# Orders, engine assignments and banks of an eight-core audio tower remade, and its bias loaded second

## The chip, the cores and the metric

One Trainium2 chip, all eight cores, each with its own eighth of the batch: 16 of 128 sequences per core, no traffic between the cores. The metric is device time in microseconds of the slowest core, taken as the median over several runs.

## The reference

```python
# per sequence: x is [250, 256]
xp = x.reshape(B, T // 2, 2, C)                                  # T // 2 = 125 tokens
fused = einsum('btkc,ock->bto', xp, conv_w) + conv_b
h = layernorm(gelu(layernorm(fused, g1, b1) + mean(xp, axis=2)), g2, b2)
a = layernorm(h)
h = h + softmax(mask(a @ qk @ a.T / sqrt(C))) @ a @ ov
n = layernorm(h)
# BitNet feed-forward: activations to 8 bits by row, weights to {-1, 0, 1} by their mean
gate = silu(bitlinear(n, w_gate)); up = bitlinear(n, w_up)       # 256 -> 1024
h = h + bitlinear(gate * up, w_down)                             # 1024 -> 256
```

## The kernel before

A core's 16 sequences are eight pairs. A sequence has 125 tokens, which lie on the partitions. Conv, skip, attention and the quantization of its output are done pair by pair (steps named `conv:p`, `turn_h:p` and so on, p from 0 to 7, or by sequence, i from 0 to 15, as in `norm_3:i`). The feed-forward goes by sequence: `make_gate:i` and `make_up:i` on TensorE fill two PSUM tensors (L1140), `silu:i` on ScalarE (L627) reads the one, `times_up:i` on VectorE (L953) multiplies by the other, `u_max:i` (L958), `u_top:i`, `u_inv:i` and `u_scale:i` find the row's quantization step, `u_round:i` (L488) and `u_int:i` (L494 on GpSimd, L633 on ScalarE) make the bf16 integers, a transposing DMA `turn_u:i` turns them, and `down:i` on TensorE (L1161) multiplies them. `ffn_scale:i` and `add_ffn:i` add the result to the rows, which are stored.

Before that, for a pair: statistics (`stats_k`, `moments_k`, L735 to L741), `var_eps_k` and the power `rstd_k` (L416, always GpSimd), `shift_k` (L769), and the normalization (`norm_k`, L544 on ScalarE), for the four layer norms k = 1, 2, a, 3. Layer norm 2 is done in one of three ways: `norm_2` with `h_scale` and `h_shift` (L429 and L434 on GpSimd), or `scale_2` and `h_finish` on VectorE (L830, L839), or for pair 2 and 7 with sums by ScalarE (`gelu_sum`, `square_2` L539) and `scale_2` (L825). `sum_x:p` (L718) adds the two halves of the input for the skip. The output of attention is normalized, and `q_max`, `q_top`, `q_inv`, `q_scale` (L925), `q_round` (L463) and `q_int` (L470 on GpSimd, L619 on ScalarE) quantize it; `turn_q:p` is its transposing DMA.

What sets the order is written out by hand as five lists of steps, one for each engine (`TENSOR_ORDER` to `SYNC_ORDER`). An engine does its list strictly in order: a step that waits holds up all that stands behind it on that engine. In which list a step stands is also its engine. In `TENSOR_ORDER` the number behind the slash is the step's PSUM bank, one of four, and a step waits until the last user of that bank has been read. The inputs are loaded by SyncE in the order of the tuple `LOADS`, one queue.

```python
def done(stage, n):
    name = ENGINE_OF[stage, n]
    steps = ORDERS[name]
    return finished[stage, name], sum(s == stage for s, _ in steps[:steps.index((stage, n)) + 1])
```

Of the kernel before, what the change touches and what calls it, by code (L numbers as in the profile page):

```python
# [1218 lines left out]
```

## Time and profile before

| | |
|---|---|
| median of 3 runs | 176.67 us (175.93 to 176.98) |
| the profiled execution | 176.45 us, slowest core's span 174.2 us |
| spans of the eight cores | 170.6 to 174.2 us |
| busy: TensorE, VectorE, ScalarE, GpSimd | 81%, 80%, 60%, 70% of the span |
| mean granted TensorE clock by core | 0.933 to 0.958 |
| chain that ended last | PE 24%, POOL 23%, DVE 22%, issue 15% |

In the profile PE is TensorE's matmuls and PEld its weight loads, DVE is VectorE, ACT ScalarE, POOL GpSimd, SP SyncE. The chain that ended last is followed back from the last instruction, at each step to what released it; "issue" is time in which the engine waited for nothing that the profile shows. No engine has a third of it, so no one engine bounds the whole kernel.

### The profile page before, as it was taken

What the parts mean: (1) busy time and instruction counts of PE and PEld (TensorE: products, weight loads), DVE (VectorE), ACT (ScalarE), POOL (GpSimd) and SP (SyncE); (2) the same over time, 40 slices, a digit from 0 to 9 for tenths busy, and PEclk for the clock granted to TensorE, in tenths of its full rate; (3) what the DMA queues carried; (4) which work ended last, traced back from release to release, by engine and by line L of the source; (5) the groups of instructions that cost most, each with busy time, mean ns of one, the idle gap of its engine ahead of it and who ended that gap; (6) DMA issues with size and microseconds to landing.
All of it is one profiled execution on the core that took longest, in us unless ns stands there. A gap on an engine that the chain in (4) does not pass through costs nothing.

```text
span 174.2 us, 2892 instructions; the slowest of 8 cores (170.6 to 174.2 us)
## 1 busy us (share of the span) xinstructions
PE 141.4 (81%) x790; PEld 110.6 (64%) x790; DVE 138.8 (80%) x360; ACT 105.0 (60%) x194; POOL 121.2 (70%) x203
## 2 busy tenths in 40 slices
...
GB/s 85 271 270 369 321 298 294 108 0 0 0 4 2 2 2 0 0 6 28 0 30 0 0 36 0 30 66 0 80 127 4 57 169 82 102 214 196 178 126 169
DMA packets 25465, 16.22 MB, mean 93 GB/s; under 512 B 21957, under 2 KB 22655, under 8 KB 25066
## 3 DMA queue, kind: packets, MB, share of 16 engines
...
## 4 chain that ended last, share of the span: by engine, by line
PE 24%; POOL 23%; DVE 22%; issue 15%; DMA 1%; ACT 1%; DVEq 0%; POOLq 0%; ACTq 0%
PE ring L1161 8%; POOL u L494 6%; PE up_ps L1140 5%; PE gate_ps L1140 5%; PE ring L1079 4%; DVE stats L735 4%; DVE zx L718 4%; POOL u L488 3%; POOL rstd L416 3%; DVE statsa L735 2%; POOL hT_lo L443 2%; DVE rows L803 2%; POOL q L470 2%; POOL rstda L416 2%; DVE rows L839 2%
## 5 line engine op out<-in xcount | busy, mean ns | idle before, releaser
L1048 PE MATMUL ring<-conv_sb,xT 128*125 128x256 f32 x128 | 34.7, 418 | 3.6 <-DMA xT<-in_x_turned 3.5
L1048 PEld LDWEIGHTS ring<-conv_sb,xT 128*125 128x125 f32 x128 | 24.9, 205 | 8.9 <-DMA xT<-in_x_turned 3.8
L416 POOL TENSOR_TENSOR rstd<-var_eps,neg_half 125x2 f32<-125x2 f32 x24 | 18.6, 818 | 8.9 <-DVE var_eps L758 8.0
L1140 PE MATMUL up_ps<-w_tern,qT 128*125 128x512 bf16 x64 | 18.4, 413 | 7.1 <-issue 7.0
L1161 PE MATMUL ring<-w_tern,uT 128*125 128x256 bf16 x128 | 18.4, 299 | 6.3 <-issue 6.2
L1161 PEld LDWEIGHTS ring<-w_tern,uT 128*125 128x125 bf16 x128 | 16.6, 154 | 9.1 <-issue 8.4
L953 DVE TENSOR_TENSOR u<-u,up_ps 125x1024 f32<-125x1024 f32 x16 | 19.3, 1208 | 1.4 <-PE up_ps L1140 0.9
L627 ACT ACTIVATE u<-gate_ps,step_gate 125x1024 f32<-125x1024 f32 x16 | 17.8, 1112 | 3.4 <-PE gate_ps L1140 2.5
L958 DVE TENSOR_REDUCE u_max<-u 125x1 f32<-125x1024 f32 x16 | 19.2, 1208 | 0.0
L1140 PE MATMUL gate_ps<-w_tern,qT 128*125 128x512 bf16 x64 | 17.4, 396 | 1.3 <-issue 1.2
L488 POOL TENSOR_SCALAR u<-u,u_scale 125x1024 f32<-125x1024 f32 x15 | 16.8, 1120 | 0.6
L1140 PEld LDWEIGHTS up_ps<-w_tern,qT 128*125 128x125 bf16 x64 | 8.6, 147 | 13.3 <-issue 10.5
L528 ACT ACTIVATE rows<-rows 125x512 f32<-125x512 f32 x6 | 3.8, 628 | 19.7 <-DVE rows L803 19.7
L544 ACT ACTIVATE n<-rows,shift,rstd 125x256 f32<-125x256 f32 x16 | 8.7, 593 | 10.5 <-DVE shift L769 10.5
L494 POOL TENSOR_SCALAR u<-u 125x1024 bf16<-125x1024 f32 x5 | 13.9, 2778 | 0.0
L411 POOL TENSOR_TENSOR var_eps<-mv,eps 125x2 f32<-125x2 f32 x16 | 3.8, 235 | 12.2 <-DVE mv L741 12.0
L1140 PEld LDWEIGHTS gate_ps<-w_tern,qT 128*125 128x125 bf16 x64 | 8.6, 142 | 5.7 <-issue 2.9
L443 POOL TENSOR_TENSOR hT_lo<-hT,hT_hi 128x500 fp32r<-128x500 f32 x8 | 10.1, 1265 | 2.3 <-DVE hT_hi L856 1.4
L633 ACT ACTIVATE u<-u 125x1024 bf16<-125x1024 f32 x10 | 10.6, 1055 | 1.8 <-POOL u L488 1.8
L735 DVE BATCH_NORM_STATS2 stats<-rows 125x6 f32<-125x256 f32 x28 | 10.9, 411 | 0.3 <-POOL rows L448 0.3
L718 DVE SCALAR_TENSOR_TENSOR zx<-xT,b_cols 128x250 f32<-128x250 f32 x16 | 11.0, 734 | 0.0
L544 ACT ACTIVATE hn<-rows,shifta,rstda 125x256 f32<-125x256 f32 x16 | 8.9, 593 | 2.9 <-DVE shifta L769 2.9
(128 smaller groups left out, 373.3 us busy)
## 6 DMA issues: line engine op xcount, KB each, us to landing
xT<-in_x_turned SPq DMA_DIRECT2D x7, 500.0 KB, 10.5
...
```

What stands on the lines that cost most here:

```text
L416: pool.tensor_tensor(rstd[k][0:T, pair(p)], var_eps[k][0:T, pair(p)], neg_half[0:T, :], ALU.pow).then_inc(signal(f"rstd_{k}", p), 1)
L488: pool.tensor_scalar(values, values, u_scale[0:T, i:i + 1], ROUNDER, ALU.mult, ALU.add).then_inc(signal("u_round", i), 1)
L494: pool.tensor_scalar(u16[0:T, i % U16_BUFS, :], u[0:T, i % U_BUFS, :], -ROUNDER, None, ALU.add).then_inc(signal("u_int", i), 1)
L544: act.activation(dst, src, ACT.Identity, bias=shift[k][0:T, i:i + 1], scale=rstd[k][0:T, i:i + 1]).then_inc(signal(f"norm_{k}", i), 1)
L627: act.activation(u[0:T, i % U_BUFS, :], gate_ps[0:T, :], ACT.Silu, scale=step_gate[0:T, i:i + 1]).then_inc(signal("silu", i), 1)
L718: last = dve.scalar_tensor_tensor(out=zx[:, p % ZX_BUFS, :, c, :], in0=xT[:, pair(p), c, :], scalar=b1_cols[:, c:c + 1], in1=xT[:, pair(p) ...
L735: dve.bn_stats(stats[k][0:T, i, :], src).then_inc(signal(f"stats_{k}", i), 1)
L953: dve.tensor_tensor(u[0:T, i % U_BUFS, :], u[0:T, i % U_BUFS, :], up_ps[0:T, :], ALU.mult).then_inc(signal("times_up", i), 1)
L958: dve.tensor_reduce(u_max[0:T, i:i + 1], u[0:T, i % U_BUFS, :], AX_X, ALU.max, apply_absolute_value=True).then_inc(signal("u_max", i), 1)
L1048: pe.matmul(dst, xT[:, PAIR * p + n, j, :], conv_sb[:, j, :], start=(j == 0), stop=False)
L1140: last = pe.matmul(dst[0:T, hh * FH:(hh + 1) * FH], qT[:, p % Q_BUFS, (i % PAIR) * CC + c, 0:T], wT[:, c, hh * FH:(hh + 1) * FH], start=(c ...
L1161: last = pe.matmul(dst[0:T, 0:C], uT[:, i % UT_BUFS, j, 0:T], wdT[:, j, :], start=(j == 0), stop=(j == FC - 1))
```

## The change

`LOADS` has `bias` second, ahead of the first sequence's input; it was fifth. A GpSimd form of `q_scale` is new. All five lists are written anew, with new banks. The arithmetic steps and their number stay, as do all buffers.

```diff
 SCALAR_ORDER = """
-    gelu:0 gelu:1 attn_hi:1 attn_hi:0 weight_abs:0 norm_2:3 norm_2:2 norm_a:1 norm_a:0 weight_abs:1 gelu_sum:5
+    attn_hi:1 gelu:0 attn_hi:0 gelu:1 weight_abs:0 norm_2:2 gelu_sum:5 norm_a:0 norm_a:1 norm_2:3 gelu_sum:4
...
-LOADS = ("conv_w0", "first_xT0", "conv_w1", "first_xT1", "bias", "xT1", "b1", "ln1", "xT2", "ln2", "qk", "ov",
+LOADS = ("conv_w0", "bias", "first_xT0", "conv_w1", "first_xT1", "xT1", "b1", "ln1", "xT2", "ln2", "qk", "ov",
          "xT3", "xT4", "w_raw0", "w_raw1", "w_raw2", "xT5", "xT6", "xT7")
...
+            def q_scale_of(p):
+                pool.wait_ge(*done("q_inv", p))
+                pool.tensor_scalar(q_scale[0:T, pair(p)], q_inv[0:T, pair(p)], QUANT_TOP, None,
+                                   ALU.mult).then_inc(signal("q_scale", p), 1)
...
-                     "shift_2": shift_2}
+                     "shift_2": shift_2, "q_scale": q_scale_of}
```

Steps that change their engine:

| from | to | steps |
|---|---|---|
| GpSimd | ScalarE | `u_int` 0, 3, 5, 12; `q_int` 0, 1 |
| GpSimd | VectorE | `q_int:2`; `h_scale` 3, 4; `h_shift:1`; `u_scale` 0, 7, 13; `down_step` 0, 2, 12, 15; `var_eps_1:7`, `var_eps_2:5`, `var_eps_a:0` |
| VectorE | GpSimd | `q_scale` 0, 1, 4, 5, 6, 7; `down_step:6`; `var_eps_1` 0, 2; `var_eps_2` 2, 4 |
| ScalarE | VectorE | `norm_3` 6, 10, 11; `q_int:5`; `copy_hT:7`; `copy_pT:1` |
| VectorE | ScalarE | `hT_hi:4` |

The order on the engines is shown at three places. The first is VectorE where the feed-forward of sequence 0 starts. Before, with the two L825 (`scale_2:15` and `scale_2:14` of the pair that ScalarE sums) ahead of the first L953 (`times_up:0`):

```order
L825 SCALAR_TENSOR_TENSOR rows<-rows,neg_mean,vec 125x256
L830 SCALAR_TENSOR_TENSOR rows<-rows,mv,vec 125x256
L916 TENSOR_SCALAR q_top<-q_max 125x2
L830 SCALAR_TENSOR_TENSOR rows<-rows,mv,vec 125x256
L921 RECIPROCAL q_inv<-q_top 125x2
L825 SCALAR_TENSOR_TENSOR rows<-rows,neg_mean,vec 125x256
L925 TENSOR_SCALAR q_scale<-q_inv 125x2
L740 BN_AGGR mv<-stats 125x2
L741 BN_AGGR mv<-stats 125x2
L953 TENSOR_TENSOR u<-u,up_ps 125x1024
```

In the changed kernel the rows around `times_up:2` (L959), with those same two steps (now L831):

```order
L959 TENSOR_TENSOR u<-u,up_ps 125x1024
L952 TENSOR_SCALAR q<-n 125x512
L904 RECIPROCAL p_inv<-p_sum 125x2
L831 SCALAR_TENSOR_TENSOR rows<-rows,neg_mean,vec 125x256
L922 TENSOR_SCALAR q_top<-q_max 125x2
L831 SCALAR_TENSOR_TENSOR rows<-rows,neg_mean,vec 125x256
```

The two steps that wait for ScalarE's `square_2` stood ahead of `times_up:0` and now stand behind `times_up:2`. The row L952 is `q_int:2`, which was GpSimd's.

The second place is GpSimd in the middle of the kernel, from a `u_round` (L488, now L494) on. Before:

```order
L488 TENSOR_SCALAR u<-u,u_scale 125x1024
L463 TENSOR_SCALAR n<-n,q_scale 125x256
L470 TENSOR_SCALAR q<-n 125x512
L443 TENSOR_TENSOR hT_lo<-hT,hT_hi 128x500
L494 TENSOR_SCALAR u<-u 125x1024
L456 TENSOR_TENSOR step_gate<-q_top,w_step 125x2
```

Now (L500 is `u_int`, L476 `q_int`):

```order
L476 TENSOR_SCALAR q<-n 125x512
L412 TENSOR_TENSOR var_eps<-mv,eps 125x2
L417 TENSOR_TENSOR rstd<-var_eps,neg_half 125x2
L494 TENSOR_SCALAR u<-u,u_scale 125x1024
L500 TENSOR_SCALAR u<-u 125x1024
L444 TENSOR_TENSOR hT_lo<-hT,hT_hi 128x500
L483 TENSOR_TENSOR u_scale<-u_inv,step_quant 125x1 x2
```

L500 stands here only once in the whole list, for `u_int:1`, where L494 stood five times; L476 once, where L470 stood four times.

The third place is ScalarE around the last of the attention's `exp` (L595, now L601) and the `silu` (L627, now L633). Before:

```order
L595 ACT_TABLE_LOAD
L595 ACTIVATE probs,p_sum<-ring,neg_max 125x125
L544 ACTIVATE n<-rows,shift,rstd 125x256 x2
L580 ACTIVATE aT<-ring 128x500
L595 ACTIVATE probs,p_sum<-ring,neg_max 125x125 x3
```

Now:

```order
L601 ACT_TABLE_LOAD
L601 ACTIVATE probs,p_sum<-ring,neg_max 125x125 x4
L580 CAST hT_hi<-hT 128x500
L594 COPY v_sb<-ring 125x512
L609 COPY pT<-ring 125x250 x2
L550 ACTIVATE n<-rows,shift,rstd 125x256 x2
L633 ACT_TABLE_LOAD
L633 ACTIVATE u<-gate_ps,step_gate 125x1024
L586 ACTIVATE aT<-ring 128x500
L639 ACTIVATE u<-u 125x1024
L625 ACTIVATE q<-n 125x512
L601 ACT_TABLE_LOAD
```

A `silu` now stands between two groups of `exp`, so the table is changed there and back again; and at the start an `attn_hi` cast stands ahead of the first `gelu`, with a table load between them. ScalarE's list holds 11 table loads, and held 8.

## Rows read from the trace of the kernel before

**Rows 1.** The page, first part: busy time of each engine (share of span), instructions.

```profile
PE 141.4 (81%) x790; PEld 110.6 (64%) x790; DVE 138.8 (80%) x360; ACT 105.0 (60%) x194; POOL 121.2 (70%) x203
```

**Rows 2.** Windows of 10 us: busy time per engine, granted clock, DMA share, GB/s.

```profile
core 7: us, PE busy (x) PEld busy (x) DVE busy (x) ACT busy (x) POOL busy (x), PEclk, DMA share, GB/s
40.00:50.00 10.00, 7.83 (x53) 6.97 (x52) 9.80 (x30) 7.05 (x13) 8.54 (x12) 0.94 0.00 0
...
90.00:100.00 10.00, 5.40 (x20) 3.77 (x19) 8.12 (x20) 4.02 (x9) 5.67 (x12) 0.66 0.01 1
...
110.00:120.00 10.00, 8.63 (x60) 6.98 (x59) 8.98 (x23) 8.76 (x19) 9.82 (x17) 1.00 0.22 42
120.00:130.00 10.00, 8.97 (x60) 7.33 (x59) 6.55 (x26) 6.05 (x12) 9.92 (x12) 1.00 0.35 66
```

**Rows 3.** Waits of VectorE, who for whom: us in total, times, longest.

```profile
DVE rows L825 <- ACT xT L539: 5.1, 1, 5.1
DVE shift L769 <- POOL rstd L416: 5.0, 3, 3.0
```

**Rows 4.** Timeline of VectorE and GpSimd at 31 us: start, duration, instruction.

```profile
31.28 1.27 POOL L429 TENSOR_TENSOR rows<-rows,vec 125x512 f32<-125x512 f32 x1
31.34 2.88 DVE L718 SCALAR_TENSOR_TENSOR zx<-xT,b_cols 128x250 f32<-128x250 f32 x2
...
32.63 1.32 POOL L434 TENSOR_TENSOR rows<-rows,vec 125x512 f32<-125x512 f32 x1
```

**Rows 5.** Groups of instructions by form: count, busy us, mean ns, idle before.

```profile
L718 DVE SCALAR_TENSOR_TENSOR zx<-xT,b_cols 128x250 f32<-128x250 f32 x16 | 11.0, 734 | 0.0
...
L839 DVE SCALAR_TENSOR_TENSOR rows<-rows,rstd,vec 125x256 f32<-125x256 f32 x8 | 5.0, 666 | 0.0
...
L769 DVE SCALAR_TENSOR_TENSOR shifta<-mva,rstda 125x2 f32<-125x2 f32 x8 | 4.2, 531 | 0.5 <-POOL rstda L416 0.5
...
L769 DVE SCALAR_TENSOR_TENSOR shift<-mv,rstd 125x2 f32<-125x2 f32 x11 | 4.0, 360 | 5.0 <-POOL rstd L416 5.0
```

**Rows 6.** Two of those groups by line: duration ns min/median/max, first and last start.

```profile
L718 DVE SCALAR_TENSOR_TENSOR zx<-xT,b_cols x16: 447/474/1481, 16.2 to 61.1; 128x250 f32<-128x250 f32 x16
...
L769 DVE SCALAR_TENSOR_TENSOR shifta<-mva,rstda x8: 146/258/1268, 30.7 to 108.6; 125x2 f32<-125x2 f32 x8
```

**Rows 7.** Groups by form again: the prices of the steps that move.

```profile
L953 DVE TENSOR_TENSOR u<-u,up_ps 125x1024 f32<-125x1024 f32 x16 | 19.3, 1208 | 1.9 <-ACT u L627 1.1 <-PE up_ps L1140 0.8
...
L494 POOL TENSOR_SCALAR u<-u 125x1024 bf16<-125x1024 f32 x5 | 13.9, 2778 | 0.0
...
L633 ACT ACTIVATE u<-u 125x1024 bf16<-125x1024 f32 x10 | 10.6, 1056 | 2.4 <-POOL u L488 2.4
...
L544 ACT ACTIVATE n<-rows,shift,rstd 125x256 f32<-125x256 f32 x16 | 8.7, 592 | 10.5 <-DVE shift L769 10.5
...
L470 POOL TENSOR_SCALAR q<-n 125x512 bf16<-125x512 f32 x4 | 6.7, 1684 | 0.4
...
L429 POOL TENSOR_TENSOR rows<-rows,vec 125x512 f32<-125x512 f32 x4 | 5.1, 1281 | 0.0
...
L595 ACT ACT_TABLE_LOAD x3 | 3.8, 1283 | 0.1
...
L990 DVE TENSOR_SCALAR u<-u 125x1024 bf16<-125x1024 f32 x1 | 1.1, 1099 | 0.0
```

**Rows 8.** Timeline of all engines from 89 to 97 us.

```profile
89.64 1.14 ACT L627 ACTIVATE u<-gate_ps,step_gate 125x1024 f32<-125x1024 f32 x1
...
91.88 0.48 DVE L825 SCALAR_TENSOR_TENSOR rows<-rows,neg_mean,vec 125x256 f32<-125x256 f32 x1 [5.14 <-ACT xT L539]
...
95.12 1.94 PE L1140 MATMUL up_ps<-w_tern,qT 128*125 128x512 bf16 x4 [4.60 <-issue]
```

**Rows 9.** Timeline of the start: core 7, then core 2's bias matmul.

```profile
2.60 0.56 SPq L308 DMA_DIRECT2D bias_c<-in_bias  x1
...
8.11 3.54 PE L1048 MATMUL ring<-conv_sb,xT 128*125 128x256 f32 x8 [4.20 <-DMA xT<-in_x_turned]
...
11.05 0.38 PE L1051 MATMUL ring<-bias_rows,bias_ones 64*125 64x256 f32 x1 [0.49 <-DVE bias_rows L666]
```

More of the change, by code:

```diff
@@ new lines @@
+    add_att:7 stats_3:7 add_att:6 stats_2:12 stats_3:6 stats_2:13 moments_3:3 moments_2:6 stats_3:4 shift_a:5
+    moments_3:2 scale_2:13 times_up:0 u_max:0 scale_2:12 shift_3:3 h_finish:6 shift_3:2 stats_a:13 stats_a:12
+    u_top:0 moments_a:6 neg_max:4 times_up:1 q_max:2 u_max:1 u_inv:0 q_top:2 norm_3:6 shift_a:6 q_inv:2 u_top:1
+    q_scale:2 q_max:3 times_up:2 q_int:2 inv_sum:4 scale_2:14 q_top:3 scale_2:15 q_inv:3 q_scale:3 h_finish:7
+    u_scale:0 stats_a:14 u_inv:1 u_max:2 stats_a:15 times_up:3 add_att:8 moments_a:7 neg_max:5 u_max:3 shift_a:7
@@ L87 @@
+    add_ffn:15
 """
 SCALAR_ORDER = """
[L89 to L93 removed]
@@ L94 @@
-    norm_a:11 copy_aT:3 norm_a:8 att_scale:5 att_scale:4 norm_a:10 norm_a:9 exp:7 exp:6 copy_v:3 copy_hT:4 gelu:6
-    gelu_sum:15 norm_3:4 norm_3:5 gelu_sum:14 silu:0 copy_hT:5 copy_aT:4 hT_hi:5 silu:1 square_2:14 square_2:15
-    norm_3:7 norm_3:6 silu:2 exp:9 exp:8 copy_aT:5 silu:3 norm_a:13 norm_a:12 copy_v:4 copy_pT:4 silu:4 copy_hT:6
-    hT_hi:6 norm_a:14 norm_a:15 silu:5 copy_hT:7 hT_hi:7 copy_v:5 copy_aT:6 silu:6 exp:11 norm_3:9 norm_3:8
-    copy_aT:7 exp:10 exp:12 exp:13 copy_pT:5 copy_v:6 u_int:2 copy_pT:6 q_int:4 exp:15 exp:14 silu:7 norm_3:10
@@ new lines @@
+    copy_hT:0 hT_hi:0 square_2:5 square_2:4 gelu:3 weight_abs:1 weight_abs:2 norm_2:5 norm_2:4 norm_a:3 norm_a:2
+    gelu:4 norm_2:6 norm_2:7 copy_hT:1 hT_hi:1 copy_aT:0 gelu:5 exp:1 exp:0 copy_aT:1 norm_a:5 copy_v:0 norm_2:9
+    norm_2:8 copy_pT:0 norm_a:4 exp:3 exp:2 copy_v:1 norm_a:7 att_scale:1 norm_a:6 att_scale:0 copy_hT:2 hT_hi:2
+    copy_hT:3 hT_hi:3 copy_aT:2 norm_3:0 norm_3:1 copy_aT:3 norm_3:3 norm_3:2 exp:4 norm_a:8 exp:5 norm_a:9
+    copy_v:2 copy_v:3 copy_pT:2 q_int:0 copy_hT:4 exp:7 exp:6 att_scale:5 att_scale:4 hT_hi:4 gelu:6 gelu_sum:15
@@ new lines @@
+    gelu_sum:14 silu:0 norm_a:10 copy_aT:4 q_int:1 norm_a:11 square_2:15 silu:1 square_2:14 copy_hT:5 norm_3:4
+    norm_3:5 hT_hi:5 silu:2 norm_3:7 exp:9 exp:8 norm_a:13 copy_aT:5 copy_v:4 norm_a:12 silu:3 copy_hT:6 copy_pT:4
+    hT_hi:6 silu:4 copy_v:5 u_int:0 silu:5 norm_a:14 norm_a:15 copy_aT:6 exp:10 exp:11 exp:12 exp:13 hT_hi:7
+    copy_v:6 copy_pT:5 copy_pT:6 norm_3:8 norm_3:9 silu:6 copy_aT:7 u_int:2 q_int:4 exp:15 exp:14 silu:7 copy_pT:7
+    u_int:3 copy_v:7 silu:8 u_int:4 att_scale:15 att_scale:14 norm_3:12 norm_3:13 ffn_scale:1 silu:9 ffn_scale:2
```

132 lines of the change are left out of this document (61 added, 71 removed).

## The prediction

> **What bounds the kernel now.** The page's first part is read first: VectorE is busy for 138.8 us, TensorE for 141.4, GpSimd for 121.2, ScalarE for 105.0 [rows 1]. TensorE's figure is nearest to the span of 174.2 us, but the chain that ended last gives no engine more than a quarter, so the bound changes by stage. The windows show how. From 40 to 50 us VectorE has 9.80 of 10 us, and so it is in most windows from 20 to 80 us: the front (layer norms and attention of the first pairs) goes at VectorE's pace. From 110 to 130 us GpSimd has 9.82 and 9.92 of 10 us while VectorE has 8.98 and then 6.55: there VectorE waits for GpSimd. From 90 to 100 us nobody is full, TensorE has 5.40, and its granted clock is 0.66, so that part of this window ran at the lower of its two levels: something holds everybody up [rows 2]. After 140 us VectorE is near full again, then comes a tail of the last transposes and `down` products.
>
> The list of waits then names two holes in VectorE's work: 5.1 us once, before a `scale_2` that needs ScalarE's `square_2`, and 5.0 us in three waits for GpSimd's `rstd` [rows 3]. And VectorE's busy time is itself not all work. At 31.34 us two `sum_x` instructions take 2.88 us together, while GpSimd runs `h_scale` and `h_shift` from 31.28 to 33.95 us [rows 4]; alone the same instruction takes 0.47 us (the median) and at worst 1.48 [rows 6]. So an operation of the one engine stretches one of the other when both want the port that they share.
>
> **The change, part by part.** The sum is made against the profiled execution, 176.45 us (span 174.2 and 2.2 around it). The median of the runs is 176.67, 0.2 more, and 0.2 is added at the end.
>
> *Bias second.* Its DMA keeps SyncE's queue 0.56 us, and is now ahead of the first sequence's input, for which TensorE waits until 8.11 us. So conv starts up to 0.56 us later. What it buys is the bias ready earlier; on core 2 the first bias matmul waited 0.49 us for it, on the profiled core it did not wait [rows 9]. Bounds: -0.5 and +0.56. I take **+0.4**, since the slow core is the one that does not wait.
>
> *Work that moves on to VectorE.* A price per element comes from the 1024-element product, 1.21 us, or 1.18 ns each, and from the bf16 conversion, 1.10 us [rows 7]. Three steps of 512 elements with two inputs (`h_scale` twice, `h_shift` once) are 3 x 0.60 = 1.8; two `q_int` 2 x 0.55 = 1.1; three `norm_3` 3 x 0.4 = 1.2; `copy_hT` of 500 elements 0.6 and `copy_pT` of 250 0.4; less one `hT_hi` of 500, 0.6. Of the tiny steps three more `u_scale` and three more `down_step` come, six `q_scale` and one `var_eps` go: -1 x 0.15 (the shortest `shift` [rows 6]). Together 4.4, say **+4.5** (3.5 with nothing for the copies, 5.5 if the norms cost as much as on ScalarE, 0.59 [rows 7]). VectorE is nearly full in the front and in the end, so I hide none of it.
>
> *Work that leaves GpSimd.* Four `u_int` at 2.78 us, three `q_int` at 1.68 and three layer-norm steps at 1.28 are 11.1 + 5.0 + 3.8 = 20 us [rows 7], a sixth of its 121.2. Where GpSimd is full, 110 to 130 us, two of these `u_int` stood. VectorE's three waits for `rstd`, 5.0 us, are that backlog. Bounds: 0 and -5.0. I take **-4.0**.
>
> *The hole at 86.7 to 91.9 us.* VectorE's list had `scale_2:14` and `scale_2:15` ahead of `times_up:0`. These wait for `square_2`, which on ScalarE stands behind `silu:1` (89.64 us), which needs `make_gate:1`. TensorE in turn had `make_up:1` waiting for `times_up:0`, and stood for 4.60 us until 95.12, and then ran its first four matmuls in 1.94 us at the lower clock [rows 8]. In the new order `times_up:0` to `times_up:2` come first, and `square_2` has ended long before `scale_2` asks. The hole should be gone; next in line is `silu:0` itself, which then sets when VectorE may multiply. Bounds: 0 (the hole opens elsewhere) and -7 (5.1 and the slow matmuls behind it). I take **-4.0**.
>
> *The shared port.* What VectorE lost to it: `sum_x` 16 x (0.73 - 0.47) = 4.2 us, the two `shift` groups 8 x (0.53 - 0.15) + 11 x (0.36 - 0.15) = 5.3, `h_finish` 8 x (0.67 - 0.47) = 1.6 [rows 5, 6], 11 us in all. GpSimd has a sixth less to run, which by share alone would give back 1.8 us; an order that keeps large steps of the two apart can give back more. Bounds: 0 and -8. I take **-4.0**.
> The Trainium skill says in "SBUF — State Buffer", section "SBUF: two separate sides", that the pair of ports is an exclusive lock: a VectorE operation in a two-port mode or with two SBUF inputs, or a GpSimd operation, has it for the whole instruction and the other blocks. By that rule the trace agrees in rows 4, where each `sum_x` takes the remainder of a GpSimd step on top of its own time. The rule speaks against a part of the change: `h_scale` and `h_shift` have two SBUF inputs, so they now lock GpSimd out from VectorE's side.
>
> *ScalarE.* It takes four `u_int` at 1.06 us, one `q_int` net and one `hT_hi`, some 5.4 us, and gives up three norms at 0.59 and two copies, 2.7. New are three table loads at 1.28 us [rows 7]: one at the start, where ScalarE waits for VectorE anyway, and two between `exp` and `silu` in the stretch in which ScalarE has 8.76 and 6.05 us of 10 [rows 2]. Bounds: 0 and +4.0. I take **+1.3**, one load on the path.
>
> *New waits.* Five new lists make holes of their own; the old ones left two that count. Bounds: 0 and +5. I take **+1.9**, less than half of the larger old one.
>
> Sum: 176.45 + 0.4 + 4.5 - 4.0 - 4.0 - 4.0 + 1.3 + 1.9 = 172.55, and 0.2 for the median: **172.8 us**, 2.2% less. The tail (last `u_int`, its transpose, the last `down`, `add_ffn`, store) has the same steps as before, so I change nothing there.
>
> **Rivals.**
> A. *VectorE pays.* It is the engine with the least slack, and the change gives it 4.5 us. If the hole at 87 us only moves to where VectorE next waits for `silu` or `q_int`, and the new two-input steps lock GpSimd out as often as its steps locked out VectorE, only the backlog shrinks: 176.65 + 0.4 + 4.5 - 3.0 = 178.6 us, slower. It decides from the point where stretch and holes together shrink by less than the 4.9 us added. For it: 9.80 of 10 us in the front [rows 2]. Against: two holes of 5 us whose cause is seen in the order [rows 3, 8].
> B. *ScalarE takes the bound in the middle.* From 110 to 130 us it has 14.8 of 20 us. Two `u_int` (2.1) and two table loads (2.6) bring it to 19.5 [rows 2, 7], as full as GpSimd was, and the -4.0 for the backlog is not seen: 172.8 + 4.0 = 176.8 us, no change.
> C. *The port was the main loss.* If the order leaves next to none of the 11 us, and both holes go whole: 176.65 + 0.4 + 4.5 - 10 - 5.1 - 5.0 + 1.3 = 162.8 us. The rule of the Trainium skill quoted above would allow it, as it leaves no loss where the two never overlap. Against: with GpSimd still busy for 101 us and VectorE for over 130 of some 165, overlaps of steps that want the port can't all be avoided.
> D. *The change doesn't do what it says.* The orders are exact lists and the moved steps are seen in them, so the work surely moves; that the port gets no relief is rival A.
>
> **How the numbers follow.** The forecast 0.53, A 0.25, B 0.14, C 0.08. The forecast's terms by their nearer bounds give 168 to 176. The range **168.0 to 179.0** takes in A and B, and leaves out C and the far end of A. A measurement of this kernel can tell about 0.5% from no change, 0.9 us. Faster: the forecast nearly whole (0.52), C (0.08) and a little of B: **0.62**. Same: most of B and an edge of the others: **0.13**. Slower: A and a little of B: **0.25**.
>
> **What would show each step.** Bias: the first L1048 starts up to 0.6 us later and no bias matmul waits. The hole: no VectorE wait over 2 us for `square_2`, and no stretch after 80 us with a granted clock of 0.66 before the tail. GpSimd: busy 101 us, and VectorE's waits for `rstd` under 2 us. Port: `sum_x` under a mean of 0.62 us, `shift` under 0.3. VectorE: busy near 139 (4.5 more work, 4 less stretch). ScalarE: 11 table loads, busy 111 to 112. The prediction is wrong if the stretch stays at 11 us or more, if VectorE has a new wait of over 3 us after 80 us, or if ScalarE is full from 100 to 130 us and GpSimd waits for it.

## The result and the profile after

The changed kernel takes 160.32 us (median; 159.43 to 160.92), the kernel before 176.31 beside it: a ratio of 0.9085, 95% interval 0.9031 to 0.9140, so 16 us less. The forecast was 172.8, its range from 168.0. The profiled execution took 160.24 us, its slowest core's span is 158.2, and all eight lie between 155.6 and 158.2. Some executions of a kernel fall into a slower state of the chip, with a lower clock on one die, and all times and ratios here are of the others.

The page of the changed kernel, its first part and its clock slices, answers to [rows 1]:

```profile
PE 137.9 (87%) x790; PEld 108.2 (68%) x790; DVE 133.0 (84%) x368; ACT 109.7 (69%) x198; POOL 104.0 (66%) x194
...
PEclk9999999999999999999999999999999999789967
```

VectorE has more steps (368 for 360) and is busy for 5.8 us less. Its idle time fell from 174.2 - 138.8 = 35.4 us to 158.2 - 133.0 = 25.2 us, so 10.2 less. These two make the 16.0 us of span. The granted clock is at its higher level in every window of 10 us up to 130 us. From 136 to 140 us, ahead of the tail, it was 0.57, so most of that stretch ran at the lower level (window of core 5):

```profile
136.00:140.00 4.00, 4.00 (x16) 2.96 (x16) 0.89 (x1) 2.38 (x4) 1.29 (x3) 0.57 0.66 147
```

VectorE's longer waits in the kernel before, beside those of [rows 3]:

```profile
DVE bias_hi L660 <- DMA bias_c<-in_bias: 6.2, 1, 6.2
DVE rows L996 <- PE ring L1161: 5.5, 3, 3.2
...
DVE stats L735 <- PE ring L1051: 4.4, 2, 3.5
...
DVE u L953 <- PE up_ps L1140: 0.8, 1, 0.8
```

And in the changed kernel:

```profile
DVE stats L741 <- PE ring L1057: 6.9, 2, 6.0
DVE u L959 <- PE up_ps L1146: 3.9, 2, 3.5
DVE rows L1002 <- PE ring L1167: 3.5, 3, 1.8
DVE bias_hi L666 <- DMA bias_c<-in_bias: 2.2, 1, 2.2
...
DVE statsa L741 <- POOL rows L435: 0.8, 1, 0.8
```

The 5.1 us for `square_2` and the 5.0 us for `rstd` are gone. That they equal the idle time saved is chance, because other waits changed too. At the start the waits for the bias and for conv fell together from 10.6 to 9.1 us, and in the tail those for `down` fell from 5.5 to 3.5. Against that stands one new wait: near the end of the feed-forward VectorE stood for `make_up`.

```profile
140.42 1.22 DVE L959 TENSOR_TENSOR u<-u,up_ps 125x1024 f32<-125x1024 f32 x1 [3.54 <-PE up_ps L1146]
```

TensorE had waited 2.0 us for a transposing DMA just before, busy for 0.14 of the 2 us from 134 to 136, and then ran at the lower clock shown above. The wait is 3.5 us on this core and 3.6 on core 2, and under 2 us on the other six. Where VectorE begins to multiply, against [rows 8] (timeline):

```profile
77.95 1.12 ACT L633 ACTIVATE u<-gate_ps,step_gate 125x1024 f32<-125x1024 f32 x1
...
79.10 1.22 DVE L959 TENSOR_TENSOR u<-u,up_ps 125x1024 f32<-125x1024 f32 x1 [0.34 <-ACT u L633]
```

`times_up:0` now follows `silu:0` at once. The groups by form that answer to [rows 5], and the new VectorE steps:

```profile
L724 DVE SCALAR_TENSOR_TENSOR zx<-xT,b_cols 128x250 f32<-128x250 f32 x16 | 8.9, 599 | 0.0
...
L845 DVE SCALAR_TENSOR_TENSOR rows<-rows,rstd,vec 125x256 f32<-125x256 f32 x8 | 3.7, 500 | 0.0
...
L775 DVE SCALAR_TENSOR_TENSOR shift<-mv,rstd 125x2 f32<-125x2 f32 x11 | 2.1, 187 | 0.0
...
L817 DVE TENSOR_TENSOR rows<-rows,vec 125x512 f32<-125x512 f32 x2 | 1.4, 678 | 0.0
...
L782 DVE TENSOR_SCALAR n<-rows,mv,rstd 125x256 f32<-125x256 f32 x3 | 1.2, 397 | 0.0
L775 DVE SCALAR_TENSOR_TENSOR shifta<-mva,rstda 125x2 f32<-125x2 f32 x8 | 1.2, 151 | 0.0
```

The means fell from 734, 666, 360 and 531 ns to 599, 500, 187 and 151. Count times the fall gives 2.2 + 1.3 + 1.9 + 3.0 = 8.4 us; the same over all forms that both kernels have gives 10.4. The count difference and the new forms give 4.9 us of moved work, for which the forecast had 4.5.

By place (windows of the slowest core; the row of before, core 7, then that of after, core 5):

```profile
14.20:87.20 73.00, 64.99 (x369) 52.67 (x370) 69.80 (x201) 45.38 (x95) 50.09 (x70) 0.98 0.26 81
```

```profile
12.66:78.00 65.34, 62.54 (x356) 49.95 (x357) 61.95 (x198) 44.56 (x94) 44.95 (x67) 1.00 0.28 94
```

From VectorE's first statistics to `silu:0` it is 7.7 us less, nearly all of it VectorE's busy time (69.80 to 61.95), with 201 and 198 instructions. From `silu:0` to `times_up:0` it is 5.4 us less (6.57 to 1.15). From there to `times_up:15` it is the same 65 us: VectorE is busy for 3.1 us more (60.0 for 56.9) and idle for 3.3 less (4.8 for 8.1), and most of what is left idle is the new wait. The tail is 1.2 us less and the start 1.5. The cores of one run differ by more than that in when VectorE begins its statistics (12.1 to 14.2 us before, 12.5 to 14.0 now), so the 1.5 us are no part of the change's effect.

### The profile page after: what moved, and what is told of

Its sections match the earlier page's. It is cut to its first block, busy times and chain, and to the rows that moved or that the text cites. A ratio compares the mean times of both kernels' runs of the same rounds, so it can differ in the third digit from the quotient of the medians.

```text
span 158.2 us, 2893 instructions; the slowest of 8 cores (155.6 to 158.2 us)
## 1 busy us (share of the span) xinstructions
PE 137.9 (87%) x790; PEld 108.2 (68%) x790; DVE 133.0 (84%) x368; ACT 109.7 (69%) x198; POOL 104.0 (66%) x194
## 4 chain that ended last, share of the span: by engine, by line
PE 46%; DVE 18%; issue 12%; ACT 11%; DMA 7%; SPq 2%; POOL 1%; ACTq 0%; DVEq 0%; POOLq 0%
PE ring L1054 13%; PE ring L1085 8%; PE ring L1167 7%; DMA qT<-q 4%; PE gate_ps L1146 4%; PE up_ps L1146 3%; DMA xT<-in_x_turned 3%; DVE stats L741 2%; PE ring L1137 2%; PE ring L1077 2%; PE ring L1119 2%; PE ring L1057 2%; ACT hn L550 2%; DVE zx L724 2%; DVE u L959 2%
## 5 line engine op out<-in xcount | busy, mean ns | idle before, releaser
L1054 PE MATMUL ring<-conv_sb,xT 128*125 128x256 f32 x128 | 33.4, 405 | 3.0 <-DMA xT<-in_x_turned 2.3
L1054 PEld LDWEIGHTS ring<-conv_sb,xT 128*125 128x125 f32 x128 | 23.6, 196 | 8.3 <-DMA xT<-in_x_turned 2.6
L417 POOL TENSOR_TENSOR rstd<-var_eps,neg_half 125x2 f32<-125x2 f32 x24 | 19.7, 824 | 7.1 <-DVE var_eps L764 6.5
L959 DVE TENSOR_TENSOR u<-u,up_ps 125x1024 f32<-125x1024 f32 x16 | 19.4, 1215 | 4.6 <-PE up_ps L1146 3.9
L633 ACT ACTIVATE u<-gate_ps,step_gate 125x1024 f32<-125x1024 f32 x16 | 17.9, 1116 | 3.7 <-PE gate_ps L1146 3.7
L1146 PE MATMUL up_ps<-w_tern,qT 128*125 128x512 bf16 x64 | 16.8, 384 | 3.1 <-issue 3.0
L494 POOL TENSOR_SCALAR u<-u,u_scale 125x1024 f32<-125x1024 f32 x15 | 16.7, 1119 | 0.8 <-DVE u_scale L979 0.4
L639 ACT ACTIVATE u<-u 125x1024 bf16<-125x1024 f32 x14 | 14.7, 1060 | 1.3 <-POOL u L494 1.3
L1146 PEld LDWEIGHTS gate_ps<-w_tern,qT 128*125 128x125 bf16 x64 | 8.1, 139 | 8.5 <-issue 5.6
L741 DVE BATCH_NORM_STATS2 stats<-ring 125x6 f32<-125x256 f32 x16 | 6.3, 421 | 6.9 <-PE ring L1057 6.9
L444 POOL TENSOR_TENSOR hT_lo<-hT,hT_hi 128x500 fp32r<-128x500 f32 x8 | 10.4, 1300 | 1.0 <-ACT hT_hi L580 0.9
L505 POOL TENSOR_TENSOR rows<-ffn,rows 125x256 f32<-125x256 f32 x10 | 7.6, 770 | 4.5 <-ACT ffn L647 4.5
L469 POOL TENSOR_SCALAR n<-n,q_scale 125x256 f32<-125x256 f32 x16 | 7.7, 489 | 3.6 <-DVE q_scale L931 3.1
```

The lines of the kernel that those rows point to most:

```text
L417: pool.tensor_tensor(rstd[k][0:T, pair(p)], var_eps[k][0:T, pair(p)], neg_half[0:T, :], ALU.pow).then_inc(signal(f"rstd_{k}", p), 1)
L494: pool.tensor_scalar(values, values, u_scale[0:T, i:i + 1], ROUNDER, ALU.mult, ALU.add).then_inc(signal("u_round", i), 1)
L633: act.activation(u[0:T, i % U_BUFS, :], gate_ps[0:T, :], ACT.Silu, scale=step_gate[0:T, i:i + 1]).then_inc(signal("silu", i), 1)
L639: act.activation(u16[0:T, i % U16_BUFS, :], u[0:T, i % U_BUFS, :], ACT.Copy, bias=-ROUNDER).then_inc(signal("u_int", i), 1)
L741: dve.bn_stats(stats[k][0:T, i, :], src).then_inc(signal(f"stats_{k}", i), 1)
L959: dve.tensor_tensor(u[0:T, i % U_BUFS, :], u[0:T, i % U_BUFS, :], up_ps[0:T, :], ALU.mult).then_inc(signal("times_up", i), 1)
```

## The experiments

Ratios are to the kernel before, run beside. Order lists are shown by the steps that move, their neighbours around them.

**1. The front of the new lists, the rest of the old.** Every engine has the new order up to where `times_up:0` stands, and behind it the old one, with `scale_2:14` and `scale_2:15` still ahead.

```diff
 VECTOR_ORDER
-    bias_parts:0 bias_rest:0 stats_1:0 stats_1:1 moments_1:0 scale_1:0 var_eps_1:0 scale_1:1
+    bias_parts:0 bias_rest:0 stats_1:1 sum_x:0 stats_1:0 sum_x:1 moments_1:0 scale_1:0
...
     q_max:2 scale_2:14 q_top:2 scale_2:12 q_inv:2 scale_2:15 q_scale:2 times_up:0 h_finish:6
```

> All steps up to the first times_up stand as in the changed kernel (orders, engines, banks, bias second), the rest as in the kernel before. Theory port-in-the-front: the stretch that VectorE lost to GpSimd's steps before the first times_up (some 9 us less in the changed trace) is the largest part, so this kernel starts times_up:0 near 80 us and runs 161 to 166 us. Rival, GpSimd relieved of 16-bit writes in the middle: the gain stays in the part that is as before, so this kernel is at 168 to 174 us.

Measured: 0.986 (0.9759 to 0.9961), 173.72 us, a fall of 2.5 us that the interval puts anywhere from 0.7 to 4.3. `silu:0` came 65.3 us after VectorE's first statistics, as in the changed kernel. But its timeline then shows the old hole, wider:

```profile
90.90 0.48 DVE L829 SCALAR_TENSOR_TENSOR rows<-rows,neg_mean,vec 125x256 f32<-125x256 f32 x1 [7.71 <-ACT xT L543]
```

The way to `silu:0` was 7.7 us shorter, but the wait for `square_2` was 7.7 us where it was 5.1, and `times_up:0` came only 1.4 us earlier than before (78.2 us after the first statistics for 79.6).

**2. The old front, the rest of the new lists**, with `scale_2:14` and `scale_2:15` behind `times_up:2`.

```diff
 VECTOR_ORDER
-    stats_2:12 q_max:2 moments_2:6 scale_2:14 scale_2:13 q_top:2 scale_2:12 q_inv:2 scale_2:15 q_scale:2 moments_3:3
-    times_up:0 h_finish:6
+    stats_2:12 q_max:2 moments_2:6 q_top:2 q_inv:2 q_scale:2 moments_3:3 scale_2:13
+    times_up:0 u_max:0 scale_2:12 shift_3:3 h_finish:6
```

> The mirror of the run before: the front as in the kernel before (its scale_2 of pair 6 and 7 and turn_h:5 left to the rest), everything from the first times_up as in the changed kernel. Theory port-in-the-front: only the hole of 5 us and some of the backlog are won, 167 to 172 us. Rival, GpSimd relieved: 160 to 166 us.

Measured: 0.9537 (0.9486 to 0.9587), 168.02 us. `silu:0` at 87.1, `times_up:0` at 88.2. So half of the whole gain needs nothing of the front.

**3. The hole alone**, in the kernel before.

```diff
 VECTOR_ORDER
-    moments_2:6 scale_2:14 scale_2:13 q_top:2 scale_2:12 q_inv:2 scale_2:15 q_scale:2 moments_3:3 times_up:0
+    moments_2:6 scale_2:13 q_top:2 scale_2:12 q_inv:2 q_scale:2 moments_3:3 times_up:0
...
-    times_up:2 u_top:0 h_finish:7
+    times_up:2 u_top:0 scale_2:14 scale_2:15 h_finish:7
```

> The kernel before with scale_2:14 and scale_2:15 moved behind times_up:2, nothing else. Theory: the wait of 5.1 us goes and times_up:0 starts 4 to 5 us earlier, but what GpSimd owes later takes part of it back: 172 to 174 us. Rival, the hole is refilled by the next late step: 176 us, no change.

Measured: 0.9693 (0.9646 to 0.9741), 170.97 us: 5.4 us for two instructions moved, more than either theory gave. The hole goes whole; the `rstd` waits stay:

```profile
DVE shift L769 <- POOL rstd L416: 5.0, 3, 3.0
```

**4. The bf16 conversions alone**, in the kernel before.

```diff
 GPSIMD_ORDER
-    q_int:0 q_int:1 q_int:2 u_int:0 u_int:3 u_int:5 u_int:12
 SCALAR_ORDER
+    q_int:0 q_int:1 u_int:0 u_int:3 u_int:5 u_int:12
 VECTOR_ORDER
+    q_int:2
```

> The kernel before with u_int 0, 3, 5, 12 and q_int 0, 1 on ScalarE and q_int 2 on VectorE, nothing else. Theory port-in-the-front: GpSimd loses 16 us of work, VectorE's waits for rstd shrink from 5.0 us, but the front hardly changes: 172 to 175 us. Rival, GpSimd relieved is the main gain: 164 to 169 us.

Measured: 0.9902 (0.9863 to 0.9940), 174.69 us, too little to call faster at 2%. The `rstd` waits are gone, and from `times_up:0` to the end it took 76.4 us where it was 80.4, as the forecast's -4.0 says. But two `q_int` now stand ahead of `silu:0` on ScalarE, it came at 90.2 and not 87.2, and the hole was 6.9 us. A placement of mine spoiled this one; experiment 14 asks the question better.

**5 and 6. GpSimd's load back, with and without reads.** Eight spare steps at fixed places in the front of the changed kernel's GpSimd list. In 5 each is an addition of two SBUF inputs of 512 elements, in 6 two fills of 512, which read nothing. They write to raw attention weights that nobody reads any more.

```diff
+            def spare(k):
+                pool.wait_ge(*(done("spare", k - 1) if k else done("attn_lo", 0)))
+                pool.tensor_tensor(qk_sb[:, :, :], ov_sb[:, :, :], ov_sb[:, :, :], ALU.add).then_inc(signal("spare", 0), 1)
```

```diff
-                pool.tensor_tensor(qk_sb[:, :, :], ov_sb[:, :, :], ov_sb[:, :, :], ALU.add).then_inc(signal("spare", 0), 1)
+                pool.memset(ov_sb[:, :, :], 1.0)
+                pool.memset(qk_sb[:, :, :], 1.0).then_inc(signal("spare", 0), 1)
```

> The changed kernel with eight spare additions on GpSimd in the front, each of 512 elements with two inputs in SBUF (about 1.3 us), into memory that nothing reads. GpSimd is delayed by 10 us in both this and the next kernel; only this one's steps read SBUF. Theory, shared port: VectorE's stretch in the front rises by 3 to 6 us here and the time by 4 to 8 us. Rival, only GpSimd's own delay counts: this kernel and the next have the same stretch and the same time.

> The same eight places with two fills of 512 elements each (about 1.1 us together), which read nothing. Theory, shared port: VectorE's stretch stays near the changed kernel's, time up by 0 to 3 us from GpSimd's delay alone. Rival: as the kernel before it in this list.

Measured: 0.9379 (0.9306 to 0.9451), 165.33 us, and 0.9301 (0.9261 to 0.9340), 163.89 us. The first part of the two pages, with reads and then with fills:

```profile
PE 136.3 (83%) x790; PEld 105.9 (65%) x790; DVE 135.7 (83%) x368; ACT 109.4 (67%) x198; POOL 113.0 (69%) x202
```

```profile
PE 138.0 (85%) x790; PEld 107.8 (66%) x790; DVE 132.9 (82%) x368; ACT 109.4 (67%) x198; POOL 112.5 (69%) x210
```

GpSimd has 9 us more in both. With fills VectorE's busy time is unchanged (132.9 for 133.0), and with reads it is 2.7 us longer: a stretch by the port. The time differs by 1.4 us, with intervals that overlap a little. The other 3.6 us, more than the 0 to 3 expected, come with GpSimd's lateness alone: `silu:0` is 69.6 us after the first statistics in place of 65.3.

**7. The port by itself.** A kernel that leaves the whole computation out: VectorE runs each of its forms four times, alone and beside each of six GpSimd operations.

```diff
+            for s, (op, n) in enumerate(((None, 0), (tt, 26), (ts, 28), (ts16, 13), (power, 44), (fill, 34), (small, 100))):
```

> Leaves the whole computation out: VectorE runs eleven kinds of instruction four times each, beside nothing, then beside GpSimd's two-input addition, its f32 and its bf16 scaling, its power, its fill and its tiny addition. Theory, exclusive port: VectorE kinds with two SBUF inputs and the plain f32 scaling are stretched to the end of a GpSimd step that reads SBUF (up to 1.3 us beside the addition, up to 2.8 beside the bf16 scaling), statistics, reduction and the product with a PSUM input keep their time, and nothing is stretched beside the fill. Rival, shared bandwidth: every kind that reads SBUF slows by a constant factor, and long ones lose most.

The row shown names the six: a two-input addition, scaling to f32 and to bf16, powers, fills, and tiny additions, each with its count. Timeline rows of VectorE: alone up to 25 us, beside GpSimd's two-input addition up to 58 us, beside its one-operator bf16 scaling (2.79 us each) from 136 us, beside its fills from 203 us.

```profile
8.62 1.67 DVE L105 SCALAR_TENSOR_TENSOR d_o<-d_a,d_s,d_b 125x256 f32<-125x256 f32 x4
10.21 1.65 DVE L107 SCALAR_TENSOR_TENSOR d_o<-ps,d_s,d_b 125x256 f32<-125x256 f32 x4
...
16.30 0.89 DVE L110 TENSOR_SCALAR d_o<-d_a 125x256 f32<-125x256 f32 x4
...
18.40 1.39 DVE L113 BATCH_NORM_STATS2 d_st<-d_a 125x6 f32<-125x256 f32 x4
...
24.50 0.36 DVE L117 TENSOR_SCALAR d_o<-d_s 125x2 f32<-125x2 f32 x4
...
25.44 4.68 DVE L105 SCALAR_TENSOR_TENSOR d_o<-d_a,d_s,d_b 125x256 f32<-125x256 f32 x4
30.05 1.65 DVE L107 SCALAR_TENSOR_TENSOR d_o<-ps,d_s,d_b 125x256 f32<-125x256 f32 x4
...
36.14 5.19 DVE L110 TENSOR_SCALAR d_o<-d_a 125x256 f32<-125x256 f32 x4
...
46.32 1.39 DVE L113 BATCH_NORM_STATS2 d_st<-d_a 125x6 f32<-125x256 f32 x4
...
53.64 2.52 DVE L117 TENSOR_SCALAR d_o<-d_s 125x2 f32<-125x2 f32 x4
...
144.74 1.72 DVE L110 TENSOR_SCALAR d_o<-d_a 125x256 f32<-125x256 f32 x4
...
202.92 1.67 DVE L105 SCALAR_TENSOR_TENSOR d_o<-d_a,d_s,d_b 125x256 f32<-125x256 f32 x4
...
210.60 3.74 DVE L110 TENSOR_SCALAR d_o<-d_a 125x256 f32<-125x256 f32 x4
```

Beside an addition of 1.30 us four steps with two SBUF inputs take 4.68 us for 1.67 (the first of them began before GpSimd did), and four plain scalings 5.19 for 0.89: one of them per addition, however short it is by itself. With one input in PSUM (L107) nothing is added, nor to statistics (L113). A reduction of 1024 elements (four in 4.58 us alone) and a product with PSUM (four in 4.60) keep their time within 0.01 us as well, beside all six. Beside fills, two-input steps are free and plain scalings are not. The Trainium skill says in "SBUF — State Buffer", section "SBUF: two separate sides", that a step with two SBUF inputs contends only with a GpSimd operation that reads SBUF, and that the one that comes second is blocked whole. The rows beside additions and fills agree. Beside the one-operator scaling of GpSimd they do not, and the measurement decides: there a VectorE scaling takes 0.43 us (1.72 / 4) and not the rest of 2.79 us.

**8. The bias fifth again**, in the changed kernel.

```diff
-LOADS = ("conv_w0", "bias", "first_xT0", "conv_w1", "first_xT1", "xT1", "b1", "ln1", "xT2", "ln2", "qk", "ov",
+LOADS = ("conv_w0", "first_xT0", "conv_w1", "first_xT1", "bias", "xT1", "b1", "ln1", "xT2", "ln2", "qk", "ov",
```

> The changed kernel with the bias loaded fifth again. Theory: less than 0.6 us either way; where the first input lands sets the start, and the bias conversion is done before the first bias matmul in either order.

Measured: 0.9078 (0.9043 to 0.9113), 159.87 us, the same as the change. The order of this load is worth nothing that can be measured.

**9 and 10. The new front, without the hole; and with the bf16 conversions moved too.** Both are experiment 1 with more.

```diff
 VECTOR_ORDER
-    q_max:2 scale_2:14 q_top:2
+    q_max:2 q_top:2
...
-    times_up:2 u_top:0 h_finish:7
+    times_up:2 u_top:0 scale_2:14 scale_2:15 h_finish:7
```

```diff
 GPSIMD_ORDER
-    q_int:1 q_int:2 u_int:0 u_int:3 u_int:5 u_int:12
 SCALAR_ORDER
+    q_int:1 u_int:0 u_int:3 u_int:5 u_int:12
 VECTOR_ORDER
+    q_int:2
```

> The front as in the changed kernel, the rest as before, with scale_2:14 and scale_2:15 moved behind times_up:2. In the run with the new front and the old rest VectorE had silu:0 at 79.4 us but waited 7.7 us for square_2, so the front's gain went into the hole. Theory, the two parts add only together: times_up:0 starts near 80 us and the time is 160 to 164 us. Rival, the old rest can't use an earlier start for another reason (GpSimd's backlog): 167 us or more.

> The same with u_int 0, 3, 5, 12 and q_int 0, 1, 2 off GpSimd as well. Theory: the relief of GpSimd is worth 1 to 3 us more, 158 to 161 us, about the changed kernel's own time without its 4.7 us of extra work on VectorE. Rival, the relief was needed only for the old order's timing: no difference from the run before.

Measured: 0.9513 (0.9477 to 0.9548), 167.92 us, and 0.9333 (0.9291 to 0.9375), 164.63 us. So behind the new front the hole is worth 6.1 us by the ratios, and the conversions 3.2 more. Both kernels are slower than the first theory said (160 to 164 and 158 to 161 us). With the hole gone from both, the new front is worth 3.2 us by the ratios (0.9693 in experiment 3, 0.9513 here), hardly more than the 2.5 it was worth with the hole. The hole is thus not what keeps its 7.7 us from the end: from `times_up:0` on this kernel took 82.5 us, where experiment 3 took 79.0 and had 5.0 us of `rstd` waits for 5.9 here.

**11. The hole put back**, into the changed kernel.

```diff
 VECTOR_ORDER
-    moments_3:2 scale_2:13 times_up:0
+    moments_3:2 scale_2:13 scale_2:14 scale_2:15 times_up:0
...
-    inv_sum:4 scale_2:14 q_top:3 scale_2:15 q_inv:3
+    inv_sum:4 q_top:3 q_inv:3
```

> The changed kernel with scale_2:14 and scale_2:15 put back ahead of times_up:0. Theory: VectorE waits for square_2:14, which stands behind silu:1, 6 to 9 us, and the time is 166 to 169 us, so the hole undoes half of the change by itself. Rival: the new order hides it, 160 to 163 us.

Measured: 0.9378 (0.9340 to 0.9416), 165.44 us, 5.1 us more than the change (6 to 9 expected). Its timeline has both halves of [rows 8]:

```profile
84.45 0.88 DVE L829 SCALAR_TENSOR_TENSOR rows<-rows,neg_mean,vec 125x256 f32<-125x256 f32 x2 [4.38 <-ACT xT L543]
...
86.57 1.94 PE L1144 MATMUL up_ps<-w_tern,qT 128*125 128x512 bf16 x4 [4.75 <-issue]
```

**12. GpSimd's forms by themselves.** Again a kernel that leaves the computation out; 1024 elements each.

```diff
+                lambda k: pool.tensor_scalar(g_h[0:T, k, :], g_a[0:T, :], 2.0, None, ALU.add),
+                lambda k: pool.tensor_scalar(g_h[0:T, k, :], g_a[0:T, :], 2.0, 1.0, ALU.add, ALU.mult),
```

> Leaves the whole computation out: GpSimd runs nine forms on 1024 elements four times each, VectorE idle. u_int (one operator, bf16 out) takes 2.78 us and u_round (two operators, f32 out) 1.12 in the kernel; in the run of the port alone a one-operator f32 scaling took 2.78 too. Theory, the one-operator form is the slow one and not the bf16 output: forms with two operators take 1.1 us with either output, those with one 2.8. Rival, the scalar operand decides: forms with a scalar from memory take 1.1, those with a constant first scalar 2.8.

Groups by form (L61 and L65 one operator, L62 and L66 two, L68 a plain conversion):

```profile
L61 POOL TENSOR_SCALAR g_h<-g_a 125x1024 bf16<-125x1024 f32 x4 | 11.0, 2775 | 0.1
L65 POOL TENSOR_SCALAR g_o<-g_a 125x1024 f32<-125x1024 f32 x4 | 11.0, 2767 | 0.0
...
L62 POOL TENSOR_SCALAR g_h<-g_a 125x1024 bf16<-125x1024 f32 x4 | 4.1, 1043 | 0.0
L66 POOL TENSOR_SCALAR g_o<-g_a 125x1024 f32<-125x1024 f32 x4 | 4.1, 1043 | 0.0
L68 POOL CAST g_h<-g_a 125x1024 bf16<-125x1024 f32 x4 | 4.0, 1038 | 0.0
```

Neither the bf16 output nor the subtraction makes `u_int` slow: the form with one operator does, 2.77 us for 1.04.

**13. Fewer table loads**, 8 for 11, in the changed kernel.

```diff
 SCALAR_ORDER
-    attn_hi:1 gelu:0 attn_hi:0
+    gelu:0 attn_hi:1 attn_hi:0
...
-    norm_3:9 silu:6 copy_aT:7
+    norm_3:9 copy_aT:7
...
-    exp:15 exp:14 silu:7
+    exp:15 exp:14 silu:6 silu:7
```

> The changed kernel with attn_hi:1 behind gelu:0 and silu:6 behind exp:14: 8 table loads of ScalarE in place of 11. From 80 to 120 us ScalarE is busy for 9.3 to 9.97 of each 10 us. Theory, ScalarE bounds the middle: two loads of 1.28 us go from it, the time falls by 1.5 to 3 us, to 157.5 to 159. Rival, VectorE is the bound there (9.6 to 10 of 10 us as well), and silu:6 comes later: no change or 1 us slower.

Measured: 0.9279 (0.9230 to 0.9328), 164.01 us, 3.4 us slower than the change by the ratios, which neither theory gave. VectorE's waits for `silu` are 5.4 us in its profile, the longest 3.3 for `silu:6`, where the change has 0.3 in all. That is what I take for the cause; the two moves were not tried apart.

**14. Two operators in the kernel before.** Nothing moves; both 16-bit steps of GpSimd get a multiplication by 1.

```diff
-                pool.tensor_scalar(u16[0:T, i % U16_BUFS, :], u[0:T, i % U_BUFS, :], -ROUNDER, None,
-                                   ALU.add).then_inc(signal("u_int", i), 1)
+                pool.tensor_scalar(u16[0:T, i % U16_BUFS, :], u[0:T, i % U_BUFS, :], -ROUNDER, 1.0,
+                                   ALU.add, ALU.mult).then_inc(signal("u_int", i), 1)
```

> The kernel before with GpSimd's u_int and q_int written with two operators (add, then times 1), the same values. u_int from 2.78 to about 1.05 us five times and q_int from 1.68 to about 0.6 four times, 13 us off GpSimd, no step moved. Theory: as much as moving them off (the run with the 16-bit steps alone gave 1 to 2 us), 2 to 4 us: 172.5 to 174.5. Rival, a GpSimd step that ends sooner only waits: 176.

Measured: 0.9665 (0.9620 to 0.9710), 170.51 us, 5.9 us less. The `rstd` waits are gone, and the windows that answer to the last of [rows 2] show VectorE full:

```profile
110.00:120.00 10.00, 9.85 (x70) 8.19 (x69) 10.00 (x24) 9.42 (x21) 9.48 (x18) 1.00 0.22 42
120.00:130.00 10.00, 10.00 (x67) 8.29 (x67) 9.96 (x34) 9.60 (x18) 8.69 (x19) 1.00 0.52 92
```

**15. Three `sum_x` moved apart from GpSimd's steps**, on top of experiment 3.

```diff
 VECTOR_ORDER
-    scale_1:4 sum_x:4 scale_1:5
+    scale_1:4 scale_1:5
...
-    scale_1:6 stats_1:9
+    scale_1:6 sum_x:4 stats_1:9
...
-    stats_2:10 sum_x:6 moments_2:5 moments_a:2 weight_round:0
+    stats_2:10 moments_2:5 moments_a:2 sum_x:6 weight_round:0
...
-    scale_2:11 sum_x:7 moments_a:3
+    scale_2:11 moments_a:3
...
-    stats_a:9 stats_3:1
+    stats_a:9 sum_x:7 stats_3:1
```

> The kernel before without the hole (scale_2:14, :15 behind times_up:2), and sum_x:4, :6 and :7 moved behind two to six of VectorE's next steps, so that they don't start beside a step of GpSimd with two inputs. Engines and the rest of the order stay. Theory, the port makes the front long: sum_x's mean falls from 0.73 to about 0.55 us, silu:0 starts 2 to 3 us earlier than in the run without the hole (where it was 74 us after VectorE's first statistics), and the time is 168.5 to 170.5. Rival, stretch is only time in which VectorE would have waited anyway: silu:0 stays at 74 us, time 171.

Measured: 0.9469 (0.9416 to 0.9522), 167.12 us, 3.9 us less than experiment 3. The group's mean fell from 734 to 532 ns, and the way from the first statistics to `silu:0` from 73.9 us to 69.5:

```profile
L718 DVE SCALAR_TENSOR_TENSOR zx<-xT,b_cols 128x250 f32<-128x250 f32 x16 | 7.8, 532 | 0.0
```

**16 and 17. Two operators in the changed kernel**, with `u_int` 0, 3 and 5 back on GpSimd (16), or with no step moved (17, in which the doubling of a layer-norm weight gets the form too).

```diff
 SCALAR_ORDER
-    u_int:0 u_int:3 u_int:5
 GPSIMD_ORDER
+    u_int:0 u_int:3 u_int:5
```

```diff
-                pool.tensor_scalar(g1x2[:, :], g1x2[:, :], 2.0, None, ALU.mult)
+                pool.tensor_scalar(g1x2[:, :], g1x2[:, :], 2.0, 1.0, ALU.mult, ALU.mult)
```

> The changed kernel with u_int 0, 3, 5 back on GpSimd in the two-operator form, and its other u_int and q_int in that form. ScalarE loses 3.2 us of work where it is full, GpSimd gains 3.2 and loses 2.8. Theory, ScalarE bounds the middle: 157 to 159 us. Rival, VectorE bounds it: 160.

> The changed kernel with its last u_int and q_int on GpSimd (one each) and the doubling of the first layer norm's factor in the two-operator form, no step moved. Theory: 1.7 + 1.0 us off GpSimd in the middle, where VectorE is the full one, and some tenths at the start: 0 to 1 us less, 159.3 to 160.3. Rival, GpSimd still holds the middle up: 2 us less.

Measured: 0.9161 (0.9109 to 0.9214), 161.32 us, and 0.9012 (0.8957 to 0.9068), 159.41 us. In the first ScalarE is busy for 107.2 us and not 109.7, and nothing is gained, so it is not ScalarE that bounds the middle. The second may be a little faster than the change; the intervals overlap.

**18. The three small edits together**, in the kernel before: the edits of 3, 14 and 15.

```diff
 VECTOR_ORDER
-    moments_2:6 scale_2:14 scale_2:13
+    moments_2:6 scale_2:13
...
-    scale_1:4 sum_x:4 scale_1:5
+    scale_1:4 scale_1:5
...
-                                   n3[0:T, p % N3_BUFS, :, :], -ROUNDER, None,
-                                   ALU.add).then_inc(signal("q_int", p), 1)
+                                   n3[0:T, p % N3_BUFS, :, :], -ROUNDER, 1.0,
+                                   ALU.add, ALU.mult).then_inc(signal("q_int", p), 1)
```

> The kernel before with the three small edits together: scale_2:14, :15 behind times_up:2, the three sum_x moved from beside GpSimd's two-input steps, and GpSimd's u_int and q_int with two operators. Alone or in turn they gave 5.4, 3.9 and 6.0 us. Theory, they act in different stretches and add: 160.5 to 163 us, nearly the changed kernel's time without its other moves. Rival, the last two both shorten the same waits for GpSimd: 164 to 166 us.

Measured: 0.9053 (0.9020 to 0.9087), 159.66 us: the whole gain of the change, with five instructions moved and two forms altered, and with the old lists, engines and banks otherwise. The three parts, 5.4, 5.9 and 3.9 us, make 15.2 of its 16.7 us by the ratio. Here as in 3, 14 and 15 the expectation was too small. From 100 to 130 us VectorE has 29.8 of 30 us there.

## Why the prediction was wrong

The direction held and the size did not: 172.8 forecast, 160.3 measured, a miss of 12.5 us. By its own terms:

- **The shared port, the step that failed.** Its mechanism was right and its size was not. The prediction counted 11 us of stretch, set bounds of 0 and -8, and took -4.0, on the argument that two engines so busy must overlap. Measured, the stretch fell by some 10.3 us: busy time 5.8 less with 4.5 more work (10.4 by forms). An order need not keep the engines apart, only the few forms that experiment 7 shows to collide; products with an input in PSUM, statistics and reductions kept their time beside all six operations of GpSimd. Experiment 15 shows that stretch in the front is time: three `sum_x` moved, 3.9 us. This accounts for 6.3 us of the miss.
- **Hole and backlog.** I took -4.0 each; their waits went whole, 5.1 and 5.0 us (2.1 more). Each had been put lower for fear of a successor at the same place, and there is none there. Experiments 3 and 11 price the hole at 5.4 and 5.1 us, and 14 prices the backlog at 5.9.
- **New waits, +1.9.** One came, of 3.5 us for `make_up` at 140 us on the profiled core, and it is longer than this term. The total hides it, because VectorE also waited 1.5 us less at the start and 2.0 less in the tail, and the forecast had neither. Whether the tail's 2.0 are a gain of the change is not shown: cores 2 to 5 of the kernel before have 3.7 to 3.9 us of these waits, and the cores of the changed one 3.0 to 5.2.
- **ScalarE, +1.3, and the bias, +0.4.** There are 11 table loads, as forecast, and ScalarE is busy for 109.7 us, but 16 shows that relief there buys nothing. The order of the bias's load is worth nothing either (8).
- **Work on VectorE, +4.5.** 4.9 by forms, as forecast. 3.1 us of it is paid from `times_up:0` to `times_up:15`, where VectorE is full until 120 us. With the new wait it is why that stretch took the same 65 us although GpSimd's backlog had gone. The windows of the changed kernel there:

```profile
80.00:90.00 10.00, 8.27 (x54) 6.16 (x53) 9.96 (x28) 9.97 (x23) 5.12 (x9) 1.00 0.07 15
90.00:100.00 10.00, 9.54 (x61) 7.23 (x60) 9.93 (x29) 9.95 (x15) 7.70 (x16) 1.00 0.22 41
100.00:110.00 10.00, 10.00 (x69) 8.53 (x68) 9.58 (x29) 9.68 (x21) 9.23 (x17) 1.00 0.23 42
110.00:120.00 10.00, 8.72 (x55) 6.52 (x54) 10.00 (x23) 9.30 (x17) 7.22 (x15) 1.00 0.40 78
```

Together: 172.55 - 6.3 - 2.1 - 1.9 - 1.3 - 0.4 = 160.55, against the 160.24 of the profiled execution. This sum says where VectorE's time went and no more: its busy and its idle time make up the span, so it must nearly close, and it closes with the 3.5 us of the new wait against the 3.5 of start and tail. What a part is worth by itself is what the experiments show.

Of the checks, those on the hole, `rstd`, `sum_x` (599 ns) and `shift` (187 and 151 ns) came out as written. VectorE's busy time (133.0, not 139) and GpSimd's (104, not 101) did not. The wait of 3.5 us at 140 us is one of over 3 us after 80 us, which the prediction had named as a sign that it is wrong, and the granted clock was 0.57 from 136 to 140 us, before the last `times_up`. Rival C, "the port was the main loss", is what happened, at 162.8 us with a chance of 0.08, and the range had left it out. Rivals A and B fell: A by VectorE's busy time, B by experiment 16.

The price of a part depends on what stands behind it. Ahead of the old rest the new front brings 2.5 us with the hole in place (experiment 1) and 3.2 without it (9 against 3); ahead of the new rest it brings 7.7 us (168.02 in experiment 2, 160.32 with it). Moving the conversions off GpSimd as well does not free it: in experiment 10 the way from `times_up:0` to the end took 79.0 us, where with the old front (experiment 4) it took 76.4. What in the old rest takes up the earlier start is left open.

The change and experiment 18 end within 0.7 us of each other by different ways. Both have VectorE full from 80 to 120 us. The change reaches `times_up:0` sooner (66.4 us after the first statistics, for 69.7) and then takes longer (79.1 us, for 74.4), and 3.0 us of that are VectorE's busy time, 67.1 us for 64.1: the work that was moved on to it.
